# Cross attention of a two-layer decoder: the chunks for the row maxima as pairs of 64-row matmuls, the last normalisation on GpSimd

### Which function is being tuned?

```python
def _L1_xattn_ref(x, contenoised_img, Wq, Wk, Wv, Wo):
    ...
    q = q.reshape(B, SQ, NUM_HEADS, D_HEAD).transpose(0, 2, 1, 3)
    k = k.reshape(B, SKV, NUM_HEADS, D_HEAD).transpose(0, 2, 1, 3)
    v = v.reshape(B, SKV, NUM_HEADS, D_HEAD).transpose(0, 2, 1, 3)
    scale = 1.0 / jnp.sqrt(jnp.asarray(D_HEAD, dtype=q.dtype))
    scores = jnp.einsum('bhqd,bhkd->bhqk', q, k) * scale
    weights = jax.nn.softmax(scores, axis=-1)
    out = jnp.einsum('bhqk,bhkd->bhqd', weights, v)
    out = out.transpose(0, 2, 1, 3).reshape(B, SQ, E)
    return out @ Wo
...
    x = _layernorm(x + _L0_xattn_ref(x, ctx_768, mask_BxS2_bf1, L0_xattn_Wq, L0_xattn_Wk, L0_xattn_Wv, L0_xattn_Wo), axis=-1)
...
    x = _layernorm(x + _L1_xattn_ref(x, ctx_768, L1_xattn_Wq, L1_xattn_Wk, L1_xattn_Wv, L1_xattn_Wo), axis=-1)
```

### What does the change do?

In one unit the two chunks were neighbours in a list of heads and chunks, each a matmul over all 128 rows. Now a unit holds the same chunk of both heads of a pair: two matmuls of 51 rows each, one on the rows from 0 and one on the rows from 64, each into its own half of the same double bank. The chunks of both units of a pair are issued together in the even unit. The reduction writes its two maxima to the places of the two heads. The score matmuls for the exponentials stay on all rows. The normalisation that makes x_new moves from VectorE to GpSimd. Some waits of TensorE get a separate semaphore instruction behind them.

```diff
+    ROWS = 51
...
-            def max_chunk(st, u, j):
-
-                h, c = divmod(2 * u + j, MCH)
+            def max_chunks(st, u):
+
+
+                p, c = divmod(u, MCH)
                 par = st.par(1)
-                if j == 0:
-                    if u == 0:
-                        wait(pe, q_in[par], st.in_parity(1, 16 * N_QDMA))
-                    if u % PER_G == 0:
-                        wait(pe, kop_in[par][u // PER_G], st.in_parity(1, 16 * N_KDMA))
-                    wait(pe, max_taken, st.count(1, UNITS, u - 1))
+                if u == 0:
+                    wait(pe, q_in[par], st.in_parity(1, 16 * N_QDMA), passed["pe"])
+                if u % PER_G == 0:
+                    wait(pe, kop_in[par][u // PER_G], st.in_parity(1, 16 * N_KDMA), passed["pe"])
+                wait(pe, max_taken, st.count(1, UNITS, u - 1), passed["pe"])
                 k0 = (MW - 1) * c
-                last = pe.matmul(m_bank[u % 2][0:Q, j, 0:MW], q_max[:, par, h, :], kop[:, par, h // 2, k0:k0 + MW],
-                                 start=True, stop=True)
-                if j == 1:
-                    last.then_inc(max_scores, 1)
+                for strip in range(2):
+                    rows = slice(64 * strip, 64 * strip + ROWS)
+                    last = pe.matmul(m_bank[u % 2][0:Q, strip, 0:MW], q_max[rows, par, 2 * p + strip, :],
+                                     kop[rows, par, p, k0:k0 + MW], start=True, stop=True)
+                last.then_inc(max_scores, 1)
...
                 for u in range(UNITS):
-                    first = u % 2 == 0
+                    if u % 2 == 0:
+                        if st.C:
+                            scores(st, 2 * u)
+                            scores(st, 2 * u + 1)
+                        for use in st.at(u):
+                            use_misc(st, *use)
+                        if st.B:
+                            max_chunks(st, u)
+                            max_chunks(st, u + 1)
+                        continue
                     if st.C:
                         scores(st, 2 * u)
-                        if first:
-                            scores(st, 2 * u + 1)
-                    if st.B:
-                        max_chunk(st, u, 0)
-                        max_chunk(st, u, 1)
-                    if st.C and not first:
-                        scores(st, 2 * u + 1)
                     for use in st.at(u):
                         use_misc(st, *use)
-                    if first:
-                        continue
+                    if st.C:
+                        scores(st, 2 * u + 1)
...
-                    if st.D and u == 13:
-                        dve.wait_ge(rstd_ready, st.count(-1, 1, 1))
-
-                        wait(dve, out_stored, st.count(-1, 16, 0))
-                        nc.vector.tensor_scalar(x_new[:, :], resid[:, :], mv[:, 0:1], rstd[:, 0:1], ALU.subtract,
-                                                ALU.mult).then_inc(x_new_ready, 1)
...
-                        nc.vector.tensor_reduce(parts[:, 2 * u:2 * u + 2], m_bank[u % 2][0:Q, :, 0:MW],
+                        p, c = divmod(u, MCH)
+                        nc.vector.tensor_reduce(max_parts[:, 2 * p:2 * p + 2, c], m_bank[u % 2][0:Q, :, 0:MW],
                                                 AX.X, ALU.max).then_inc(max_taken, 1)
...
+                    pool.wait_ge(rstd_ready, st.count(-1, 1, 1))
+                    wait(pool, out_stored, st.count(-1, 16, 0))
+                    apart(pool, passed["pool"])
+                    nc.gpsimd.tensor_scalar(x_new[:, :], resid[:, :], mv[:, 0:1], rstd[:, 0:1], ALU.subtract,
+                                            ALU.mult).then_inc(x_new_ready, 1)
```

More of the change, by code:

```diff
@@ L552, in body @@
             def body(st):
-                parts = max_parts[:, :, :].rearrange("q h c -> q (h c)")
                 for u in range(UNITS):
```

### What did one profiled run look like?

One profiled execution on the slowest core, in us unless ns is written; L12 is line 12 of the kernel. 1 busy time (PEld: TensorE's weight loads), 2 busy tenths in 40 slices (PEclk: granted clock), 3 DMA queues, 4 the chain that ended last, 5 costly groups with the idle time before them and its releaser, 6 DMA issues. The chain is left out here.

```text
span 3497.4 us, 114385 instructions
## 1 busy us (share of the span) xinstructions
PE 3061.3 (88%) x45355; PEld 2270.7 (65%) x45355; DVE 2569.5 (73%) x3986; ACT 2122.8 (61%) x4956; POOL 1016.6 (29%) x1240
## 2 busy tenths in 40 slices
PE   7987799999999999963329888599999999999996
PEld 5655477777777777742327766367777777777764
DVE  5555688888888888848865556678888888878873
ACT  4554377777777777752215333167777777777775
POOL 3323434343343433201100000333434333343400
PEclk9998899999999999986668878699999999999998
DMA  0001766666666666600010000576767777676632
GB/s 23 14 14 40 149 139 138 139 140 139 139 140 139 141 141 140 126 24 23 19 49 2 21 19 9 103 140 134 139 137 141 138 138 141 138 140 135 137 72 67
DMA packets 288583, 346.90 MB, mean 99 GB/s; under 512 B 138770, under 2 KB 201274, under 8 KB 287962
## 3 DMA queue, kind: packets, MB, share of 16 engines
q1 hardware_dynamic: 281530, 336.70, 47.0%
q10 hardware_dynamic: 6560, 3.28, 0.3%
HBM read 248.69 MB, written 90.73 MB: 97 GB/s over the span
## 5 line engine op out<-in xcount | busy, mean ns | idle before, releaser
L589 DVE TENSOR_REDUCE xa_max_parts<-xa_m_bank 100x2 f32<-100x964 f32 x1536 | 1721.0, 1155 | 427.7 <-PE xa_m_bank L394 425.1
L498 ACT ACTIVATE xa_probs<-xa_s_bank 128x400 f32<-128x400 f32 x3072 | 1487.7, 504 | 609.2 <-PE xa_s_bank L408 533.1
L408 PE MATMUL xa_s_bank<-xa_q_exp,xa_kop 128*128 128x200 bf16 x6144 | 915.7, 251 | 32.7 <-DMA xa_q_exp<-xa_shift 19.4
L394 PE MATMUL xa_m_bank<-xa_kop,xa_q_max 128*100 128x482 bf16 x3072 | 889.2, 372 | 23.4 <-DMA xa_q_max<-q_scratch 16.8
L408 PEld LDWEIGHTS xa_s_bank<-xa_q_exp,xa_kop 128*128 128x128 bf16 x6144 | 495.4, 98 | 400.1 <-ACT xa_probs L498 131.3
L427 PE MATMUL xa_o_bank<-xa_probs,xa_v_op 128*9 128x100 f32 x24576 | 671.2, 250 | 0.0
L427 PEld LDWEIGHTS xa_o_bank<-xa_probs,xa_v_op 128*9 128x9 f32 x24576 | 487.0, 90 | 141.2 <-issue 88.7
L394 PEld LDWEIGHTS xa_m_bank<-xa_kop,xa_q_max 128*100 128x100 bf16 x3072 | 321.7, 125 | 44.4 <-DMA xa_q_max<-q_scratch 18.1
L624 POOL TENSOR_TENSOR xa_rstd<-xa_var_eps,xa_expo 100x1 f32<-100x1 f32 x64 | 34.9, 545 | 986.0 <-DVE xa_var_eps L576 986.0
L370 PE MATMUL xa_misc<-xa_ctx_k,xa_wk 96*128 96x241 f32 (+1 forms) x768 | 233.4, 390 | 11.2 <-DMA xa_ctx_k<-ctx_t 6.0
L378 PE MATMUL xa_misc<-xa_wv,xa_ctx_v 96*128 96x128 f32 x1536 | 238.6, 278 | 0.4 <-ACT xa_v_op L483 0.3
(11 more groups left out here) (223 smaller groups left out, 3196.8 us busy)
## 6 DMA issues: line engine op xcount, KB each, us to landing
k_scratch<-xa_kparts SPq DMA_DIRECT2D x128, 541.5 KB, 6.1
xa_kop<-k_scratch SPq DMA_DIRECT2D x512, 135.4 KB
xa_kop<-k_scratch SPq DMA_DIRECT2D x512, 90.2 KB
xa_ctx_k<-ctx_t SPq DMA_DIRECT2D x64, 541.5 KB, 7.7
xa_ctx_v<-ctx_t SPq DMA_DIRECT2D x64, 541.5 KB, 6.4
xa_kop<-k_scratch SPq DMA_DIRECT2D x512, 45.1 KB
xa_q_max<-q_scratch SPq DMA_DIRECT2D x128, 75.0 KB, 3.7
xa_q_exp<-xa_shift SPq DMA_DIRECT2D x512, 0.8 KB
```

The source lines that it names most:

```text
L394: last = pe.matmul(m_bank[u % 2][0:Q, j, 0:MW], q_max[:, par, h, :], kop[:, par, h // 2, k0:k0 + MW], start=True, stop=True)
L408: last = pe.matmul(s_bank[s % 2][:, Q * j:Q * (j + 2)], kop[:, par, h // 2, 128 * t:128 * (t + 1)], q_exp[:, par, h:h + 2, :], start=True, ...
L498: nc.scalar.activation(probs[:, s % NP, :], s_bank[s % 2][:, 0:4 * Q], ACT.Exp, scale=SCALE).then_inc(exp_done, 1)
L589: nc.vector.tensor_reduce(parts[:, 2 * u:2 * u + 2], m_bank[u % 2][0:Q, :, 0:MW], AX.X, ALU.max).then_inc(max_taken, 1)
```

### How fast was the old version?

| | |
|---|---|
| median of 3 runs | 3504.61 us (3497.18 to 3505.52) |
| the profiled execution | 3499.13 us, span 3497.4 us |
| TensorE matmul busy | 3061.3 us, 88% of the span |
| VectorE busy | 2569.5 us, 73% |
| ScalarE busy | 2122.8 us, 61% |
| GpSimd busy | 1016.6 us, 29% |
| mean granted TensorE clock | 0.927 of full speed |

### What was predicted before the run?

TensorE was taken to bound the cross attentions: 2.4 to 3.6 us an item saved, about 0.3 us taken back for waits, net 2.8 us times 64 items, about 180 us, giving 3325 us, range 3235 to 3430.

### Faster or slower?

Slower: a run takes 0.52% more time than it did.

| | before | after |
|---|---|---|
| median | 3504.45 us (6 runs, 3497.18 to 3512.31) | 3520.88 us (6 runs, 3519.90 to 3521.97) |
| ratio | | 1.0052, 95% interval 1.0041 to 1.0063 |
| span of the profiled execution | 3497.4 us | 3520.2 us |
| TensorE matmul busy | 3061.3 us | 3011.9 us |
| matmuls of the maxima, busy | 889.2 us | 522.8 us |

The kernel became half a per cent slower, although the matmuls of the maxima are under way for 366 us less. The difference in the mean clock doesn't come from the stretch of the change: in the batch item shown here, and over the stretches from 450 to 1420 us and from 2450 to 3230 us, the granted clock is 1.00 of full speed in both traces.

The account below looks back on a forecast made before the run.

Parts of the forecast that it names:

- the price of the shape change: Entering and leaving the half-height shape once per pair on TensorE gives back an estimated 0.1 to 0.2 us a pair.
- the size of the waits for VectorE: In light pairs TensorE waits, both units needing the pair's two buffers together; about 0.3 us an item taken back.
- TensorE sets the pace: In the two cross attentions TensorE is the limit: busy 35.96 of 36.05 us an item, VectorE 29.12, ScalarE 26.77.
- the two halves run at once: Maxima matmuls on two 64-row halves overlap: a unit costs about 0.21 us and a pair saves 0.42 us.
- the saving as forecast: TensorE's maxima, less the shape changes: net 0.2 to 0.3 us a pair, 2.4 to 3.6 us an item.
- The way to the other side: Halves run one after the other, shape changes add 0.1 to 0.2 us a pair: about 3600 us; slower given 0.07.
- The move of the last normalisation to GpSimd: Moving one 0.3 us normalisation from VectorE to GpSimd, which has room, eases the waits a little.

### Why was the prediction wrong?

The main cause of the measured 0.5%: the new order costs about 88 us, most of it waits of TensorE for VectorE's reductions, and the 64-row shape in that order saves only about 70 us. The order alone, with all 128 rows, took 3600 us (ratio 1.0251), both together 3521 us (1.0052). That the order's cost is mostly waits for VectorE's reductions was shown by letting them read half of each chunk: the order then cost 13 us by medians, 26 us by the ratios.

The forecast was 3325 us, 180 us faster: 2.4 to 3.6 us an item saved on TensorE, and 0.3 us of that taken back. An item is one of 64 batch items of 12 pairs of units each; three of these pairs hold projections of keys, three projections of values, and the others one small product each, or two. Two steps failed: the price of the shape change and the size of the waits for VectorE. Point by point:

- **That TensorE sets the pace was right.** With VectorE's reductions halved, the kernel before gained only 0.6%.
- **That the two halves run at once was right.** The four matmuls of a pair take 0.54 us to the next group, of which about 0.40 us are columns, where the four on all rows took about 0.82 us.
- **The price of the shape change was too low.** The forecast put 0.1 to 0.2 us a pair on it, from one entry into another narrow shape (0.11 us). The entry was right, 0.10 us: the same key product takes 0.56 us ahead of the maxima in strips and 0.46 us ahead of those on all rows. The exit, for which it had no row, took 0.14 us. That is 0.24 us of the 0.42 us saved. TensorE's gain is thus 0.18 us a pair, 2.2 us an item. A run with the shape alone, in the old order with two entries and exits a pair, was 2.3% slower: there a pair of units with key projections took 3.41 us instead of 3.26 us.
- **Not all of the rest is realised.** Put on top of the new order, the shape saved 70 us, 1.1 us an item. The second and third pairs with key and value projections became 0.16 to 0.19 us shorter, but the first ones only 0.05 to 0.07 us, and in the pair with the projection of q VectorE sets the pace: 3.17 us on all rows, 3.20 us in strips. In the pairs with the output projection and with turned maxima the gain is under 0.1 us. In the one with the output projection the four scores behind the maxima take 0.11 us longer than on all rows; by the trace a weight load for them waits there for ScalarE's exponential:

```profile
739.48 0.12 PEld L410 LDWEIGHTS xa_s_bank<-xa_q_exp,xa_kop 128*128 128x128 bf16 x2 [0.16 <-ACT xa_probs L502]
```

- **The waits for VectorE were foreseen but sized at 0.3 us an item; the order costs 1.4 us** (88 us in 64 items), of which at least 1.0 us (62 us) goes away when the reductions are halved. The forecast named two buffers and VectorE's small operations, but sized the wait from VectorE's total work and idle time. The two units' maxima of a pair now start 0.2 us apart, where they started 0.8 to 1.0 us apart, so VectorE gets two reductions of 1.16 us at once, and TensorE waits for a free bank wherever small VectorE operations stand ahead of them. From before to after the change the pair with q grew from 2.71 to 3.20 us, the first pair with keys from 3.26 to 3.48 us and the first with values from 3.33 to 3.45 us. The order also put the turn of x_t, which waits for VectorE, ahead of the maxima that VectorE needs next: that pair grew from 3.02 to 3.46 us, with TensorE idle for 0.68 us and then VectorE for 0.74 us. These four pairs alone are 1.3 us an item.
- **It took both misses to turn the sign.** With the saving as forecast (3.1 us an item ahead of the waits) and the order's measured 1.4 us, the kernel would have become faster, and so it would with the measured 1.1 us and the forecast 0.3 us. These are estimates: they take the two to add up.
- **The way to the other side that the forecast named,** halves one after the other and 3600 us, didn't happen. The loss came by another way.
- **The move of the last normalisation to GpSimd** was expected to ease this a little. With it undone the kernel took 3524.5 us, 0.1% more, within the uncertainty; the traces show one pair 0.08 us longer then, 5 us in all. The operation was also put at 0.3 us, its shortest time on VectorE; the mean there was 0.66 us.

Sum: the shape fell short by about 2.0 us an item (3.1 forecast, 1.1 measured; 0.9 us of this is the price of the shape change, the rest is what was not realised), the order cost 1.1 us more than forecast; times 64 this is 198 us, and forecast and result are 196 us apart.

The waits are linked. Issuing x_t behind the maxima took the kernel from 1.0052 to 1.0018 of the time before, 12 us of the 30 expected, since a wait for a free bank and one for ScalarE's copy took the place of the first. Moving the attention's two operations as well lost 7 us of that again (1.0041). With halved reductions the changed kernel was at 0.9862, and a wait for a DMA of the shift, 0.55 us in some pairs, appeared there. Of the 88 us, 13 to 26 us don't depend on the length of the reductions. They lie in pairs with keys and values, 0.04 and 0.07 us longer each, and in the pair with x_t, 0.13 us longer, less what the pairs with turned maxima win; why these pairs are longer was not tested. More buffers for the maxima, which would test the coupling directly, were not tried.

The Trainium skill, "TensorEngine Tiling (Array Packing)", section "PSUM Bottleneck", says that tiling speeds up TensorE and not the reading of PSUM. This case agrees: VectorE's reduction from PSUM stays at 1.157 us, 28 us an item.

### What carries over to other kernels?

Price a tiled shape by the group: what its columns save, less one entry and one exit (0.24 us together here), before looking at the speedup of a matmul. When work is grouped to pay that once, look at each pair of the schedule for who frees the buffer of the second half, instead of comparing total busy times: an engine that is busy four fifths of the time can still be the one that is waited for. Change the shape and the order one at a time: here each alone cost over 2%, and only both together came near to no change.

### What was not expected of the hardware?

A change between the full and the 64-row shape took 0.10 us ahead of the first matmul and 0.14 us behind the last one, together a little more than one of the 482-column matmuls (0.20 us) on which it saves time. The price is one of the group and not of the matmul: behind a group of two matmuls in strips the exit was 0.14 us as well (0.34 us to the next group, of which 0.20 us are columns). The last normalisation took 0.80 us on GpSimd in every item; on VectorE it had taken 0.34 us in some items and up to 1.28 us in others, 0.66 us in the mean. What makes it vary there stays open.

```profile
743.02 0.80 POOL L626 TENSOR_SCALAR xa_x_new<-xa_resid,xa_mv,xa_rstd 100x128 f32<-100x128 f32 x1 [0.24 <-POOL xa_rstd L622]
```
